# Perceiver cross-attention: the context's split moved to ticks 5 to 8, and the turning of the maximum put between the last key projections

## The diff under test

The uses now end with K, K, M, K, K instead of K, K, K, M, and one K fewer is spread among the maxima. M is given a tick like any other use instead of standing behind the last tick. The split moves from ticks 0 to 3 to ticks 5 to 8 and is made one step earlier, for batch n+3 in step n; step 0 also makes the one of batch 2, in ticks 0 to 3. GpSimd's code is the same: it splits each piece once ScalarE has written the high part.

```diff
@@ key_side_order
-    early, after = 4, 3
-    return v[:early] + [("F",)] + spread(v[early:] + k[:-after], maxima) + k[-after:] + [("M",)]
+    early, after = 4, 4
+    last = k[-after:]
+    return v[:early] + [("F",)] + spread(v[early:] + k[:-after], maxima) + last[:2] + [("M",)] + last[2:]
@@ in_slots
-    body = range(len(NUMBERED) - 1)
+    body = range(len(NUMBERED))
@@
-SPLITS = {0: 0, 1: 1, 2: 2, 3: 3}
+FIRST_SPLITS = {0: 0, 1: 1, 2: 2, 3: 3}
+SPLITS = {5: 0, 6: 1, 7: 2, 8: 3}
@@ ScalarE, step(b, q, r)
-                        if r is not None and t in SPLITS:
-                            split(r, SPLITS[t])
+                        if b.back == 0 and t in FIRST_SPLITS:
+                            split(r, FIRST_SPLITS[t])
+                        if b.n + 3 < NB and t in SPLITS:
+                            split(fixed(b.n + 3), SPLITS[t])
@@ VectorE, step
-                    key_use(q, r, len(NUMBERED) - 1)
@@ TensorE, step
-                    if q is not None:
-                        key_use(q, r, len(NUMBERED) - 1)
                     products(b, KT - 1)
```

More of the change, by code:

```diff
@@ L596, in step @@
                                 key_use(q, r, n)
-                        if r is not None and t in SPLITS:
-                            split(r, SPLITS[t])
+                        if b.back == 0 and t in FIRST_SPLITS:
+                            split(r, FIRST_SPLITS[t])
+                        if b.n + 3 < NB and t in SPLITS:
+                            split(fixed(b.n + 3), SPLITS[t])
                 for n in K_USES:
                     key_use(None, fixed(0), n)
-                for n in range(len(NUMBERED) - 1):
+                for n in range(len(NUMBERED)):
                     key_use(fixed(0), fixed(1), n)
```

## What the kernel has to compute

```python
# Q = _layernorm(x): 32 x 64 x 256;  K = V = ctx_1024: 32 x 1601 x 256
q = _split_heads(Q @ W_Q + b_Q)
k = _split_heads(K @ W_K + b_K)
v = _split_heads(V @ W_V + b_V)
scores = jnp.einsum('bhqd,bhkd->bhqk', q, k) * inv_sqrt_dk
weights = jax.nn.softmax(scores, axis=-1)
out = jnp.einsum('bhqk,bhkd->bhqd', weights, v)
x = x + combined @ W_O + b_O
# then an RWKV-style block and a ternary feed-forward block on 32 x 64 x 256
```

## Where the time went without the edit

| | before |
|---|---|
| median of 3 runs | 1820.89 us |
| the profiled execution's own time; its span | 1826.79 us; 1825.0 us |
| mean granted TensorE clock | 0.951 |
| TensorE busy (PE) | 1606.7 us, 88% |
| VectorE busy (DVE) | 1218.9 us, 67% |
| ScalarE busy (ACT) | 976.5 us, 54% |
| GpSimd busy (POOL) | 267.6 us, 15% |

### One profiled run, no edit

How to read it: one execution, slowest core, us unless ns; L and a number is a source line. 1 busy time by engine, 2 the same in 40 slices (tenths; PEclk the granted TensorE clock), 3 DMA queues, 4 the chain that set the end, 5 groups by cost and what they waited for, 6 DMA issues and landing times. The chain is left out here.

```text
span 1825.0 us, 53770 instructions
## 1 busy us (share of the span) xinstructions
PE 1606.7 (88%) x23612; PEld 1170.8 (64%) x23612; DVE 1218.9 (67%) x2221; ACT 976.5 (54%) x1721; POOL 267.6 (15%) x221
## 2 busy tenths in 40 slices
PE   4489999999999999999999999999987388888887
PEld 2256666666666676666667666666655277777776
DVE  6456666666676666666665766676674677887771
ACT  4246565665666565565666656565652244444442
POOL 0411111211111121111111211111101011111000
PEclk9799999999999999999999999999996699999999
DMA  5753344444333444433344444332332000000000
GB/s 174 164 166 97 97 110 110 116 117 124 97 97 106 105 121 105 125 112 97 97 110 117 110 114 127 96 97 61 86 90 70 0 6 6 7 1 6 6 6 12
DMA packets 82265, 158.00 MB, mean 87 GB/s; under 512 B 39504, under 2 KB 47968, under 8 KB 81264
## 3 DMA queue, kind: packets, MB, share of 16 engines
q1 hardware_dynamic: 82032, 154.57, 31.5%
HBM read 67.43 MB, written 8.39 MB: 42 GB/s over the span
## 5 line engine op out<-in xcount | busy, mean ns | idle before, releaser
L592 ACT ACTIVATE PR<-sc 128x512 f32<-128x512 f32 (+1 forms) x832 | 451.6, 597 | 161.4 <-PE sc L836 161.2
L641 DVE TENSOR_REDUCE mx<-ring 128x1 f32<-128x512 f32 x768 | 481.4, 681 | 58.5 <-PE ring L808 58.1
L526 POOL TENSOR_TENSOR cTl<-ctx_w,cTh 128x1024 f16<-128x1024 f32 x120 | 200.0, 1667 | 1006.2 <-ACT cTh L552 976.1
L852 PEld LDWEIGHTS out_ps<-PR,V 128*32 128x32 f32 x13312 | 214.7, 111 | 115.6 <-issue 76.7
L836 PE MATMUL sc<-QS,KS 128*128 128x128 f16 (+1 forms) x3328 | 259.6, 222 | 27.4 <-DVE QS L664 27.1
L852 PE MATMUL out_ps<-PR,V 128*32 128x64 f32 x13312 | 283.0, 224 | 0.1
L636 DVE SCALAR_TENSOR_TENSOR Kl<-ring,bk_c,Kh 128x512 f16<-128x512 f32 (+1 forms) x256 | 162.1, 634 | 170.7 <-ACT Kh L570 170.7
L836 PEld LDWEIGHTS sc<-QS,KS 128*128 128x128 f16 (+1 forms) x3328 | 223.4, 100 | 80.6 <-DVE QS L664 30.2
L570 ACT ACTIVATE Kh<-ring,bk_c 128x512 f16<-128x512 f32 (+1 forms) x256 | 152.1, 595 | 219.9 <-PE ring L786 219.9
L799 PE MATMUL ring<-wvh,cTh 128*128 128x256 f16 (+1 forms) x832 | 230.1, 277 | 36.0 <-DVE mx L641 34.4
L808 PE MATMUL ring<-KS,QS 96*128 96x512 f16 x768 | 257.8, 389 | 3.4 <-DVE Kl L636 0.9
(11 more groups left out here) (179 smaller groups left out, 1869.2 us busy)
## 6 DMA issues: line engine op xcount, KB each, us to landing
ctx_w<-in_ctx_T SPq DMA_DIRECT2D x32, 1601.0 KB, 7.3
KS<-Kh SPq DMA_DIRECT2D x512, 100.1 KB
KS<-Kl SPq DMA_DIRECT2D x256, 100.1 KB
QS<-q_rows SPq DMA_DIRECT2D x32, 192.0 KB, 3.2
q_rows<-qh SPq DMA_DIRECT2D x16, 256.0 KB, 4.7
xN<-in_x SPq DMA_DIRECT2D x4, 512.0 KB, 5.6
q_rows<-ql SPq DMA_DIRECT2D x8, 256.0 KB, 4.9
out_dram<-res SPq DMA_DIRECT2D x8, 256.0 KB, 2.1
```

The source lines that it names most:

```text
L526: pool.tensor_tensor(cTl[n % 2][:, :, w], ctxT[n % 2][:, :, w], cTh[n % 2][:, :, w], ALU.subtract).then_inc(ctx_split, 1)
L592: act.activation(PR[p_buf(b, t)][0:m, 512 * (j % 2):512 * (j % 2) + 512], sc[j % SC][0:m, :], ACT.Exp).then_inc(exped, 1)
L641: dve.tensor_reduce(mx[:, p, g:g + 1], bank[:, :], AX.X, ALU.max).then_inc(out_ring["B"], 1)
L852: last = pe.matmul(out_ps[32 * j:32 * j + 32, e, o, :], with_ones(b.par, t, h, r), PR[p_buf(b, t)][0:r, TQ * h:TQ * h + TQ], start=(t == 0 ...
```

## Forecast, written ahead of the run

The prediction took TensorE to bound the attention stage, busy 1165.56 of 1235.00 us. Its terms, 25 + 28 + 15 - 10 = 58 us off 1820.9, gave about 1763 us, within 1738 to 1798.

## Timing with the edit

The edit saved 2.3% of the run time.

The change makes the kernel faster: 1781.68 us, the median of 4 runs (1777.86 to 1782.74), against 1824.05 us for the kernel before in the same comparison. The ratio is 0.9766, with a 95% interval of 0.9738 to 0.9795.

What follows compares the result with a forecast made beforehand.

Steps and rivals of the forecast that it cites:

- The split's three terms: Attention, split moved to ticks 5 to 8: 28 us of wait and 15 us of lost clock gained, 10 us given back.
- the value projections' wait: TensorE's value projections wait 34.4 us for late maxima; about 28 us should go once VectorE's finish runs without GpSimd's split.
- the clock that fell behind it: TensorE's granted clock fell to 0.71 over 3 us behind such a stall; some 15 us of lost clock should return.
- what would come back: ScalarE's split pieces beside K evictions, and eight maxima in a row meeting VectorE in ticks 4 and 5: 10 us lost.
- The pool of 25 us: TensorE's lost clock in the attention stage, at a granted clock of 0.98: about 0.02 x 1235 = 25 us.
- The wait for QS: Next batch's first scores wait 25.3 us over 31 batches for VectorE's copy; two key projections cover it, gaining 25 us.
- The way to the other side: GpSimd's pieces delay VectorE's low-part K operations: 56 us back, 20 more from lost slack, about 1840 us; slower by over 1%: 0.04.

## Looking back

### Why the prediction was right, and which term of it was mis-sized

The prediction was 1763 us within 1738 to 1798, faster with 0.86. The kernel takes 1781.7 us: the direction and the range hold. The forecast gain of 58 us was 16 too large, and it was the gain forecast from hiding one wait of TensorE that was too large by that much. (A step is one batch of the attention, and its 13 ticks are counted from the starts of its scores. Times by step are from the traces.)

**The main cause, shown.** Before the change GpSimd subtracted the context's high part (pieces of 2.0 to 2.16 us) while VectorE finished the preceding batch. VectorE's multiply of 128x128 took 1.97 to 2.11 us beside a piece and 0.29 without; one of its two small writes took up to 2.13 us where it takes 0.25. The maxima started late, the ring of four banks filled, and TensorE's value projections waited, 34.4 us in sum. With the split moved to ticks 5 to 8 and nothing else the kernel takes 1790.5 us, 33.3 us less than before. With the subtractions alone put back beside the finish, in the changed kernel, it takes 1814.4 us; held back some 2 us longer, until just behind the finish, 1782.3 us. So what counts is what GpSimd runs beside, and neither when ScalarE casts nor how early the low part is ready.

The trace shows the two engines in turn at SBUF, with whole instructions as the unit: the multiply that began at 804.29 us, 0.17 us behind a 2.00 us piece, ended 0.14 us behind it. The Trainium skill states the rule in "SBUF — State Buffer", section "Who interferes with whom": a VectorE instruction with two SBUF inputs, or in a 2-port mode, shares a port pair with GpSimd and waits for the whole instruction that has it, and tensor_reduce never contends. This case's trace agrees on both counts: the multiply reads two SBUF tiles and took 2.11 us for 0.29, while four maxima beside a piece took 2.48 us, as without one.

**The split's three terms, right in sum and in part by luck.** The prediction gave 28 us for the value projections' wait, 15 for the clock that fell behind it, and took off 10 for what would come back, a net 33. The split alone measured 33.3. In steps, nine of 42.3 to 42.4 and five of 40.8 us became 39.1, and the short ones rose from 38.8 to 39.1. The stall itself is the 2.0 us between 38.8 and 40.8, fourteen times 28 us. The clock's share can be read off too: a long step at a granted clock of 0.96 takes some 1.55 us more than one at 1.00 (42.35 against 40.8), nine times 14 us. The pool of 25 us that the prediction took its 15 from came from a clock rounded to 0.98; 14 us is all that these steps lost.

Behind the stalls the clock fell to 0.71 over 3 us in some steps and stayed at 1.00 in others, and the stall's length does not say in which: it stayed at 1.00 behind stalls of 2.29 and 2.30 us and fell behind one of 2.04 us. What decides it is not shown. With the split moved, the steps from the second on are all at 1.00, which is the 2.4 GHz level; so are those of the kernel with the subtractions put back beside the finish, whose stalls last up to 1.5 us.

What came back with the split alone is 0.3 us in every step, some 9 us over the attention: ticks 8 and 9 are 0.67 us longer than in a short step before and tick 3 is 0.34 us shorter. That the longer ticks are ScalarE's casts beside its evictions of K is argued from their place, not shown. The luck is that the prediction put its 10 us on these casts and on the eight maxima in a row together, and the split alone has only the casts.

**The wait for QS, the term that was mis-sized.** The prediction let the whole 25.3 us that the next scores wait for VectorE's copy into QS turn into gain. The wait did vanish, but the new order of the uses alone moved the time from 1823.8 to 1827.4 us, no gain, and on top of the split it gave 8.8 us (1790.5 to 1781.7). Two things took the rest:

- The transposes of the maximum had been free. Behind the last key projection they cost next to nothing: tick 12 takes 3.17 us there, 2.34 without the 0.83 us wait, against 2.27 with no transposes in it, and in that 2.27 TensorE's weight loads wait twice 0.21 us for exponentials. Between the last key projections the transposes cost TensorE 0.40 us: tick 11 takes 4.13 us against 3.73 with them at the end, while tick 12 falls by 0.90, from 3.17 to 2.27. Net 0.5 us a step, about 15 us over the attention, instead of the 0.83 us a step that the row of waits shows. This term was 25 us in the sum.
- A new wait stepped in, which the prediction had put at nothing. With the scores of the next batch starting earlier, TensorE reaches the first maxima sooner after the score rows' transfers are issued, and in some steps sooner than the rows land (up to 1.5 us). With the eight transfers of the low parts left out per batch, every step takes 38.5 or 38.6 us and the kernel 1774.8 us, 7 us less. Together: 15 less 7 is 8 us, near the measured 8.8. The start and the end of the attention, which differ by about 3 us between single traces, are not in this sum, so its closeness should not be leaned on.

**Why the order alone gains nothing.** The steps by ticks, in us, show where its gain went:

```
                                              ticks 0-3   4-10    11-12   step
before, a short step                            13.22     18.33    7.24   38.79
new order of the uses alone, a short step       13.22     19.29    6.39   38.90
split moved alone                               12.87     19.00    7.23   39.10
both, transposes behind the last K              12.87     19.29    6.90   39.06
the full change                                 12.87     19.30    6.39   38.56
```

With the order alone, ticks 11 and 12 become 0.85 us shorter, all that the wait promised, but ticks 4 to 10, into which the last maxima moved from tick 11, become 0.96 us longer. With the split moved, the casts have already made ticks 4 to 10 longer, and the new order adds only 0.3 us there. So the two halves of the change each pay in ticks 4 to 10, but not both in full; why they share that price is not shown. By the same table the whole change gives back 0.6 us a step against a short step before (0.97 longer in ticks 4 to 10, 0.35 shorter in 0 to 3), some 18 us, where the prediction took off 10. One can therefore also book the miss there and under the 7 us of score rows, and leave the QS term at its 25 us (28 + 14 + 25 - 18 - 7 = 42 us, the measured gain); the runs with one part put back, which move one thing at a time, give the account in the two points above.

**The way to the other side did not come.** VectorE's low-part operations of K were to be held up by GpSimd in ticks 5 to 8, some 1.8 us each. They take 162.1 us in sum before and after. With the split alone moved, 14 of them lie wholly within a piece of GpSimd's of 2.14 us, and each takes 0.75 us, as elsewhere. They have one operand in PSUM and one in SBUF. By the same section of the Trainium skill, an instruction with at most one SBUF input outside the 2-port modes does not contend; these 14 agree.

**What stays open.** Besides why ticks 4 to 10 do not grow by both amounts and what decides whether the clock falls, about 2 to 4 us of the difference between single kernels is set at the start of the attention, where the first scores wait for QS for 0.26 us after and 1.86 us before, and no run took that apart.

### What to carry to other kernels

Where GpSimd and VectorE both work on SBUF, look for VectorE operations whose longest duration is many times their shortest (here 2.11 against 0.29 us), and move GpSimd's work beside operations like those that kept their time here, the maxima and the low-part operations of K, which read PSUM; an engine that is far from busy can still set the pace of the bounding one in this way. A wait on the bounding engine is worth its length only if nothing was being done in it for free and nothing stands ready right behind it: ask what work would have to move out of the hole, and which transfer the earlier start will overtake. And check whether steps alternate before using a sum of waits divided by the number of steps: here a mean of 1.1 us a step was about 2.2 us in every second one and 0.28 us in the others.

### What the runs showed of the hardware that was not expected

Whether the collision costs anything hangs on tenths of a microsecond: the writes of combT got through in 0.42 us where GpSimd's next piece started 0.23 us behind the first of them, and took 2.29 us where it started 0.09 us behind it. Behind a 2.29 us stall of TensorE the granted clock was 0.71 over the next 3 us in one step and 1.00 in another, and behind one of 2.04 us it was 0.71: of fourteen such stalls, in the same place of their steps, nine were followed by a fall and five were not.
